# The last stage of a graph-attention and experts kernel, worked in three parts of its nodes

## What was changed

The pulled rows are taken in three parts of 12, 12 and 8 tiles. For each part VectorE masks, merges, normalizes, ranks, gates, sums and hands over to the store before it begins the next, and ScalarE gates the last 4 tiles of each part. The merge of the clamped edges and b2 on the first 16 tiles move ahead of the fourth group of the scan; b2 on the others is added inside parts 1 and 2. The expert units are spread as 0, 5, 5 and 3 ahead of the four groups, and 4 are left behind the scan. The branch around a second window, which this input doesn't take, now lies ahead of the first part on VectorE and ScalarE.

```diff
-EXPERTS_FIRST, EXPERTS_COUNTING, EXPERTS_SCANNING = 9, 1, 4
+EXPERTS_FIRST, EXPERTS_COUNTING, EXPERTS_SCANNING = 9, 1, (0, 5, 5, 3)
...
-FIRST_PULLED = 24
...
-RESULT_VEC, RESULT_ACT = ((0, 12), (12, 23)), (23, 32)
+
+PARTS = ((0, 12), (12, 24), (24, 32))
+ACT_GATED = (4, 4, 4)
...
+B2_FIRST = 16
+VEC_FIRST, VEC_TURN = 59, 67
...
+        pulled_late = hid.rearrange("p x t -> p (x t)")[:, 0:NT * SROW].rearrange("p (t s) -> p t s", t=NT)
...
-            for n, (a, b) in enumerate(RESULT_VEC + (RESULT_ACT,)):
+            for n, (a, b) in enumerate(PARTS):
                 sp.wait_ge(S("result"), n + 1)
                 sp.dma_start(view[:, a:b], h2[:, a:b, :]).then_inc(S("stored"), 16)
-            sp.wait_ge(S("stored"), 16 * (len(RESULT_VEC) + 1))
+            sp.wait_ge(S("stored"), 16 * len(PARTS))
...
+                    to = pulled_late if later else pulled
+                    pool.indirect_dma_start(out=to[:, t, :], out_offset=None, in_=d_seg,
                                             in_offset=bass.IndirectOffsetOnAxis(i_end[:, t:t + 1], 0))\
-                        .then_inc(S(f"pulled_in{t // FIRST_PULLED}"), 16)
+                        .then_inc(S(f"pulled_in{sum(t >= b for _, b in PARTS)}"), 16)
                 wait("turn_done", every(i, 1, 1))
 
...
+            def fade_of(ready, value):
+                act.wait_ge(S(ready), value)
+                return act.activation(fade[:], fade[:], ACT.Exp)
+
             def window(i, first=False):
 
                 for q in range(GROUPS):
-                    if first and 0 < q < GROUPS - 1:
-                        for _ in range(EXPERTS_SCANNING):
+                    if first:
+                        for _ in range(EXPERTS_SCANNING[q]):
                             next(expert_work, None)
+                    if first and q == GROUPS - 1:
+                        fade_of("fade_shift", 1).then_inc(S("faded"), 1)
                     act.wait_ge(S("shift_ready"), every(i, GROUPS, q + 1))
...
-                    act.wait_ge(S("fade_shift"), 1)
-                    act.activation(fade[:], fade[:], ACT.Exp).then_inc(S("faded"), 1)
                     for _ in expert_work:
                         pass
-                for n in range(2):
-                    act.wait_ge(S("fade_shift"), every(i, 2, 2 + n))
-                    act.activation(fade[:], fade[:], ACT.Exp).then_inc(S("act_scan"), 1)
+                    fade_of("fade_shift", 2).then_inc(S("act_scan"), 1)
+                else:
+                    for n in range(2):
+                        fade_of("fade_shift", every(i, 2, 1 + n)).then_inc(S("act_scan"), 1)
 
...
+            for n, (a, b) in enumerate(PARTS):
+                act.wait_ge(S("part_shift"), n + 1)
+                act.activation(fade[:, :, a:b], fade[:, :, a:b], ACT.Exp).then_inc(S("part_faded"), 1)
+                act.wait_ge(S("part_var"), n + 1)
+                act.activation(gate[:, 2, a:b], gate[:, 1, a:b], ACT.Sqrt).then_inc(S("root_ready"), 1)
+                act.wait_ge(S("soft_shift"), n + 1)
+                act.activation(gate[:, 8:12, a:b], gate[:, 8:12, a:b], ACT.Exp).then_inc(S("soft_exp"), 1)
+                act.wait_ge(S("gates_ready"), n + 1)
+                for t in range(b - ACT_GATED[n], b):
+                    for x in range(NE_EXP):
+                        y = y_exp[:, t, x * D:(x + 1) * D]
+                        last = act.activation(y, y, ACT.Copy, scale=gate[:, 8 + x, t:t + 1])
+                last.then_inc(S("act_gated"), 1)
...
-                for _ in range((GROUPS - 2) * EXPERTS_SCANNING):
+                for _ in range(sum(EXPERTS_SCANNING)):
...
+            def merge(part, sent, value, t=slice(0, NT), ready="fade_shift"):
+
+                m, s_ = part[:, t, 0:HEADS], s5(part[:, t, HEADS:SROW])
+                then(TT(new_m[:, t], acc_m[:, t], m, ALU.max))
+                TT(fade[:, 0, t], acc_m[:, t], new_m[:, t], ALU.subtract)
+                TT(fade[:, 1, t], m, new_m[:, t], ALU.subtract).then_inc(S(ready), 1)
...
+                    if not later and q == GROUPS - 1:
+                        clamped_part()
+                        add_b2(slice(0, B2_FIRST))
...
-                if not later:
-                    clamped_part()
...
-                merge(carried, "act_scan", every(i, ACT_TURN, GROUPS + 2))
-                if not later:
-                    add_b2(slice(0, NT))
-                for n, tiles in enumerate((slice(0, FIRST_PULLED), slice(FIRST_PULLED, NT))):
-                    size = tiles.stop - tiles.start
-                    dve.wait_ge(S(f"pulled_in{n}"), every(i, 16 * size, 16 * size))
-                    masked(pulled[:, tiles], nonempty[:, tiles], tiles)
-                merge(pulled, "act_scan", every(i, ACT_TURN, GROUPS + 3))
+                merge(carried, "act_scan", every(i, ACT_TURN, GROUPS + 1 if later else GROUPS + 2))
+                if later:
+                    for n, (a, b) in enumerate(PARTS):
+                        dve.wait_ge(S(f"pulled_in{n}"), every(i, 16 * (b - a), 16 * (b - a)))
+                    masked(pulled_late, nonempty_late[:], slice(0, NT))
...
+            for n, (a, b) in enumerate(PARTS):
+                t, size = slice(a, b), b - a
+                dve.wait_ge(S(f"pulled_in{n}"), 16 * size)
+                masked(pulled[:, t], nonempty[:, t], t)
+                merge(pulled, "part_faded", n + 1, t, "part_shift")
+                A_, A2, den = agg[:, t], agg2[:, t], new_m[:, t]
+                mean, var, root = gate[:, 0, t], gate[:, 1, t], gate[:, 2, t]
+                score, soft, rank = gate[:, 4:8, t], gate[:, 8:12, t], gate[:, 12:16, t]
+                by_node = lambda v: v.rearrange("p e t -> p t e")
+                all_x = lambda v: v.unsqueeze(1).to_broadcast([P, NE_EXP, size])
...
+                if a < B2_FIRST < b:
+                    add_b2(slice(B2_FIRST, b))
+                elif a >= B2_FIRST:
+                    add_b2(t)
+                dve.wait_ge(S("root_ready"), n + 1)
...
+                own_t, y_own = tiles_of((a, b - ACT_GATED[n]))
+                then(TT(y_own, y_own, tall(gate[:, 8:12, own_t].rearrange("p e t -> p t e"), D), ALU.mult))
+                dve.wait_ge(S("act_gated"), n + 1)
+                _, y4 = tiles_of((a, b))
                 for x in range(NE_EXP):
                     ins = TT(h2[:, t], h2[:, t], y4[:, :, x, :], ALU.add)
                     if x < NE_EXP - 1:
```

More of the change, by code:

```diff
@@ L66 @@
 OOB = 1e6
-N_VAR = 3 * NG + 1
 ACT_TURN = GROUPS + 3
-EXPERTS_FIRST, EXPERTS_COUNTING, EXPERTS_SCANNING = 9, 1, 4
+EXPERTS_FIRST, EXPERTS_COUNTING, EXPERTS_SCANNING = 9, 1, (0, 5, 5, 3)
 COLUMNS = 768
@@ L86 @@
 FIRST_FILLS, FILLS = (0, 1), (2, 2, 3, 5)
-RESULT_VEC, RESULT_ACT = ((0, 12), (12, 23)), (23, 32)
+PARTS = ((0, 12), (12, 24), (24, 32))
+ACT_GATED = (4, 4, 4)
 VEC_HIST, VEC_MORE = 5, 6
 VEC_SORT = 92
-VEC_TURN = 71
+B2_FIRST = 16
+VEC_FIRST, VEC_TURN = 59, 67
 F32 = mybir.dt.float32
@@ L249, in build @@
         i_start, i_end = sb("i_start", [P, NT], I32), sb("i_end", [P, NT], I32)
-        nonempty = sb("nonempty", [P, NT])
+        nonempty, nonempty_late = sb("nonempty", [P, NT]), sb("nonempty_late", [P, NT])
         i_first = sb("i_first", [P, 1], I32)
@@ L490, in _, with window @@
             pool.wait_ge(S("zero_written"), 16)
-            def window(i):
+            def window(i, later=False):
                 def wait(name, value):
@@ L524, in window, with later_window @@
                             .then_inc(S("carry_scattered"), 16)
-                    pool.indirect_dma_start(out=pulled[:, t, :], out_offset=None, in_=d_seg,
+                    to = pulled_late if later else pulled
+                    pool.indirect_dma_start(out=to[:, t, :], out_offset=None, in_=d_seg,
                                             in_offset=bass.IndirectOffsetOnAxis(i_end[:, t:t + 1], 0))\
-                        .then_inc(S(f"pulled_in{t // FIRST_PULLED}"), 16)
+                        .then_inc(S(f"pulled_in{sum(t >= b for _, b in PARTS)}"), 16)
                 wait("turn_done", every(i, 1, 1))
+            def later_window(i):
+                pool.wait_ge(S("y_read"), 2 * NG)
+                window(i, True)
             window(0)
-            further(pool, 2, window)
+            further(pool, 2, later_window)
         @block.scalar
@@ L1294, in _ @@
             s5 = lambda v: v.rearrange("p t (h c) -> p t h c", h=HEADS)
[L1296 to L1301, removed]
+            def merge(part, sent, value, t=slice(0, NT), ready="fade_shift"):
[3 more added lines that the diff above has]
+                TT(fade[:, 1, t], m, new_m[:, t], ALU.subtract).then_inc(S(ready), 1)
                 dve.wait_ge(S(sent), value)
[L1303 to L1306, removed]
+                then(dve.tensor_copy(acc_m[:, t], new_m[:, t]))
+                then(TT(acc_s[:, t], acc_s[:, t], tall(fade[:, 0, t], 1 + NE_EXP), ALU.mult))
+                then(TT(s_, s_, tall(fade[:, 1, t], 1 + NE_EXP), ALU.mult))
```

(86 more changed lines are left out.)

## The program it belongs to

```python
def ffn(x):                                  # x: layernorm of the stream h
    h = (x @ W_gat).reshape(M, 4, 4)         # 4 heads, 4 experts
    e = leaky_relu(a_src[src] + a_dst[dst])
    e_max = segment_max(e, dst)
    ee = exp(e - e_max[dst])
    alpha = ee / (segment_sum(ee, dst)[dst] + 1e-16)
    agg = segment_sum(h[src] * alpha[:, :, None], dst) + b_gat
    scores = (layernorm(agg) * ln_gamma + ln_beta).reshape(M, 4, 4).mean(1)
    topk_s, topk_i = top_k(scores, 2)
    w = softmax(topk_s)
    for ei in range(4):
        g = where(topk_i == ei, w, 0).sum(-1)
        out = out + g * (gelu(x @ W1[ei] + b1[ei]) @ W2[ei] + b2[ei])
    return out
h = h + ffn(layernorm(h))                    # the kernel's output
```

## Baseline

| what | value |
|---|---|
| time, median of 3 runs | 954.97 us |
| time of the profiled execution | 953.68 us |
| its span | 951.9 us |
| VectorE busy | 539.9 us (57%) |
| TensorE busy (matmuls) | 568.2 us (60%) |
| ScalarE busy | 177.2 us (19%) |
| VectorE in the stretch 860 to 880 us | 0.00 us |
| VectorE in the stretch 900 to 940 us | 34.98 us |

### Its profile

The page is one execution under the profiler, slowest core; times in us unless marked ns, Lnnn a source line. Parts: engine busy times, 40 slices in busy tenths (PEclk is TensorE's granted clock), DMA queues, the critical chain, the costliest instruction groups (busy, mean ns, idle before and its releaser), DMA issues.

```text
span 951.9 us, 7340 instructions
## 1 busy us (share of the span) xinstructions
PE 568.2 (60%) x2215; PEld 380.9 (40%) x2215; DVE 539.9 (57%) x1945; ACT 177.2 (19%) x300; POOL 299.1 (31%) x292
## 2 busy tenths in 40 slices
PE   2659697989797979969001943211049997354400
PEld 1236464755565655646001632100137674123300
DVE  3599989886667777934111543111168506660288
ACT  2513222323232324211000000000000013220213
POOL 3242324222222020207774027777600000066000
DMA  5000020000000000011110000011000000120001
GB/s 178 7 1 6 0 53 0 8 1 8 3 6 3 1 2 1 3 23 14 8 8 5 1 1 3 5 8 8 7 0 1 1 2 31 41 32 9 1 2 44
DMA packets 27875, 12.82 MB, mean 13 GB/s; under 512 B 21850, under 2 KB 25769, under 8 KB 27442
## 3 DMA queue, kind: packets, MB, share of 16 engines
q1 hardware_dynamic: 20466, 9.37, 3.8%
q0 software_dynamic: 7360, 2.89, 3.1%
HBM read 7.89 MB, written 5.02 MB: 14 GB/s over the span
## 4 chain that ended last, share of the span: by engine, by line
PE 37%; DVE 31%; issue 19%; another core or an unknown queue 4%; ACT 3%; POOL 3%; DMA 2%; SPq 1%; DVEq 0%; POOLq 0%; ACTq 0%
PE ps L743 10%; PE ps L823 9%; DVE arena L1274 8%; PE ps L781 6%; PE ps L837 2%; PE ps L806 2%; PE ps L848 2%; POOL stat L455 2%; PE ps L706 2%; PE ps L803 1%; ACT arena L547 1%; PE ps L732 1%; DVE h L1574 1%; DVE h L1113 1%
## 5 line engine op out<-in xcount | busy, mean ns | idle before, releaser
L823 PE MATMUL ps<-arena 128*128 128x128 bf16 x450 | 115.9, 430 | 151.7 <-remote 95.6
L823 PEld LDWEIGHTS ps<-arena 128*128 128x128 bf16 x450 | 77.7, 174 | 192.0 <-issue 119.9
L743 PE MATMUL ps<-arena 128*128 128x65 f32 x512 | 115.4, 417 | 48.0 <-POOL arena L461 30.0
L743 PEld LDWEIGHTS ps<-arena 128*128 128x128 f32 x512 | 112.2, 332 | 68.6 <-POOL arena L461 34.3
L511 POOL DMA_INDIRECT arena<-d_tab,si x132 | 125.0, 947 | 40.3 <-issue 40.3
L547 ACT ACTIVATE arena<-ps 128x512 f32<-128x512 f32 (+2 forms) x161 | 89.8, 584 | 249.6 <-PE ps L837 99.1
L1274 DVE TENSOR_SCALAR arena<-tb 128x128 bf16<-128x128 bf16 (+1 forms) x448 | 57.1, 201 | 91.5 <-issue 91.5
L455 POOL TENSOR_TENSOR stat<-stat,half 128x4 f32<-128x4 f32 x24 | 32.5, 1356 | 207.7 <-DVE stat L1075 207.7
L1274 DVE TENSOR_SCALAR arena<-lb 128x128 bf16<-128x128 bf16 (+1 forms) x448 | 55.3, 207 | 71.8 <-issue 65.4
L848 PE MATMUL ps<-w_outp,arena 128*128 128x64 f32 x256 | 57.5, 411 | 44.1 <-issue 40.6
L525 POOL DMA_INDIRECT arena<-d_seg,i_end x32 | 30.7, 960 | 159.3 <-DMA d_seg<-arena 149.8
(11 more groups left out here) (276 smaller groups left out, 696.5 us busy)
## 6 DMA issues: line engine op xcount, KB each, us to landing
arena<-d_tab,si POOLq DMA_INDIRECT x132
arena<-in_src SPq DMA_DIRECT2D x1, 1024.0 KB
arena<-in_dst SPq DMA_DIRECT2D x1, 1024.0 KB
d_blocks<-key_a SPq DMA_DIRECT2D x1, 1024.0 KB
d_seg<-arena SPq DMA_DIRECT2D x2, 480.0 KB, 2.5
arena<-in_h_q,q_idx POOLq DMA_INDIRECT x32, 2.6
d_ad<-a_dst,i_start POOLq DMA_INDIRECT x32
arena<-d_seg,i_end POOLq DMA_INDIRECT x32
```

The costliest lines, as they stand in the source:

```text
L743: last = pe.matmul(ps[:, 2 + m, j * (D + 1):(j + 1) * (D + 1)], att[:, b % 2, j, m, :], vals[:, b % 2, h, :], start=True, stop=True)
L823: ins = pe.matmul(ps[:, bank_, 0:P], lo[:, f::n], hi[:, f::n], start=first and f == 0, stop=last and f == n - 1)
```

## A guess before measuring

Behind the scan the kernel was taken as bound by VectorE and what it waits for. Parts from 883, 60 us of them and 3 for the last store gave 946 of span; 1 to 2 added, likeliest 948 us, range 936 to 968.

## Timing with the edit

The kernel now needs 2.7% more time.

With the change the kernel takes 979.36 us (median of 9 runs, 977.5 to 983.14), beside 954.94 us before: 1.0269 times as long, 95% interval 1.025 to 1.0287. The profiled execution has a span of 978.9 us, beside 951.9.

A forecast was written before the change was run, and what follows sets the result against it.

The forecast's parts named there:

- The step that failed: VectorE behind the scan: carried merge finished near 880 us, branch of 2.8 us passed, never short of rows from 883.
- The sum: End of the kernel: 883 + 60 for the three parts + 3 for the last store is 946 against 952 of span.
- small operations cost on 12 tiles nearly what they cost on 32: VectorE's three parts: some 45 small operations cost nearly as much on 12 tiles, so parts need about 20, 21, 19 us.
- The way to the other side: Branch among the pulls: engine code not arriving holds part 0 until about 900, time 963 us; chance of slower overall 0.37.
- Work moved ahead of the pulls: Ahead of the last scan group: clamped merge and half of b2, plus spread experts, start the pulls 22 us later, near 858.
- The terms that the forecast names: Delay of the pulls: clamped merge about 10 us, b2 8.70 / 2, an extra expert unit ahead of the second group about 3.
- its 22: Start of GpSimd's pulls: estimated 22 us later than before, near 858 us, with their end near 900.

## Afterwards

### Why the prediction was wrong

Forecast were 948 us, faster by 0.7%, in a range of 936 to 968; measured were 979.36 us, slower by 2.7%.

**Main cause.** The carried merge got its exponential only behind the last pull, so none of the three passes ran beside the pulls. On ScalarE that exponential stands behind the last two expert evacuations, and TensorE's products for them came very slowly while GpSimd's pulls ran: the last 16 matmuls took 22.4 us (evacuations at 882.64 and 905.06) where they take 3.4 without pulls beside them (872.17 and 875.58, in a run that held the pulls back). VectorE stood still for 30.66 us, from 876.8 to 907.4. With all experts ahead of the fourth scan group the exponential came at once, part 0 ran beside the pulls, and the time fell from 979.36 to 963.73 us. In the profiled pair the exponential ends 9.3 us later than before, counted from the store of the first scan group, and from there to the end it takes 71.5 us in place of 54.8. Together that is 26 us, beside 24.4 of measured loss. The slow products are not new: the kernel before lost some 18 us to them (its evacuations at 878.40 and 882.01, where 860.4 and 863.8 would be the pace of its next group). They cost some 25 with the change, and those 7 us more are most of the 9.3; the rest of the loss is the three passes, which found nothing to run beside.

**The step that failed** was that VectorE would finish the carried merge near 880 and begin part 0 at 883. The rows arrived for that (875.93), but the merge ended at 910.2 and part 0 began at 913.2, 30 us late. The sum took the exponential as free when asked for and left out that four expert units stood ahead of it in ScalarE's order. Of the 30.7 us of wait some 25 are the slow products: the last evacuation came at 905.06, where 879.9 would be the pace of the run that held the pulls back (7.1 us behind the start of its matmuls). The other 5 to 6 us are the expert units themselves. Without the whole wait the span would be 948 by subtraction, beside 946 in the sum; no run shows that.

**What held.** The pulls start at 858.8 (forecast 858) and end at 899.8 (900). The branch costs 2.9 us, and the parts take 20.2, 22.6 and 20.1 us (20, 21 and 19). That small operations cost on 12 tiles nearly what they cost on 32 was too strong: from the mask to the gates, without b2, VectorE needed 12.4 us on 12 tiles and 19.6 on 32. Still, three such passes came to 36 us, 16 more than one, and with one part in place of three the kernel took 967.34 us. So even the forecast gain was small. The three passes need 16.7 us more behind the exponential than the single pass, and only overlap can repay that. No variant that was run beat the kernel before; the best were 0.6% slower.

**The way to the other side** was seen, but in the wrong place and too small. It read ScalarE's wait of 21.8 us in the trace of before as code that doesn't arrive during pulls, let it strike at the branch, released part 0 near 900, and came to 963. It was TensorE's products that were late: in the run with the pulls held back the same evacuations followed their matmuls at once. With the experts early ScalarE's exponential ran beside the pulls as soon as it was asked for (884.08), so its code did arrive, and the branch took 2.8 to 2.9 us in every run where it can be seen, with pulls beside it too. And they lay ahead of the merge, so that the exponential, the rest of the merge and the branch still followed.

**Work moved ahead of the pulls** delayed them as forecast, by 22.3 us counted from the store of the first scan group: 10.3 for the clamped merge, 4.4 for b2 and 7.6 for two groups that wait longer for their exponentials. The terms that the forecast names come to some 17, so the rest of its 22 was a fair guess. What the delay costs was put at nothing, and no run isolates it. With the three parts alone, the clamped merge, half of b2 and the experts back in their old places, the pulls started 22.3 us sooner, the exponential came 19.1 us sooner than with the change, and the kernel took 963.19 us, still 0.6% slower than before. VectorE stood still there for 29.7 us, of which only 6 to 7 are slow products; most is for expert units that were still ahead of the exponential. So by this estimate the order of ScalarE's work alone forbids the overlap there.

What stays open is why the slow stretch begins when it does. Before the change it caught the expert products of the last group but one. With the three parts alone, whose work up to there is nearly the same, it began one group of experts later. One difference is on record: b2 on 16 tiles ran beside the pulls there, and one pull took 5.01 us. Whether that matters, no run shows.

### What to carry to other kernels

Before a stage is cut into parts to overlap with transfers, list what each part waits for on every engine in program order: a short exponential behind a queue of expert evacuations made all the overlap impossible here. Price the extra passes (16.7 us here) and ask how much earlier the first pass must start to repay them. A wait on an engine whose input is long recorded as done is a warning about the producer, and here it came back in every order that left expert products beside the pulls, for some 6 to 25 us.

### What the hardware showed

While GpSimd issues a long run of indirect transfers, one per 1.25 us, other engines can fall to a slow, even pace. TensorE needed 1.40 us for each pair of weight load and matmul (22.4 / 16); VectorE, alone, started one small operation per 0.70 us in the run that held the pulls back. In the gather stage of the kernel before, where both worked, VectorE started one operation per 1.40 us and TensorE needed 2.76 us per pair (44.1 / 16, from the first two evacuations of this timeline):

```profile
453.19 0.60 ACT L632 ACTIVATE y_exp<-ps 128x512 f32<-128x512 f32 x1 [12.51 <-remote]
...
467.87 0.20 DVE L1274 TENSOR_SCALAR arena<-tb 128x132 bf16<-128x132 bf16 x1 [1.20 <-issue]
...
469.27 0.20 DVE L1274 TENSOR_SCALAR arena<-tb 128x132 bf16<-128x132 bf16 x1 [1.20 <-issue]
...
497.30 0.60 ACT L632 ACTIVATE y_exp<-ps 128x512 f32<-128x512 f32 x1 [43.51 <-remote]
...
502.96 0.60 ACT L547 ACTIVATE arena<-ps 128x512 f32<-128x512 f32 x1 [5.06 <-remote]
...
508.50 0.60 ACT L547 ACTIVATE arena<-ps 128x512 f32<-128x512 f32 x1 [4.94 <-remote]
```

The last two evacuations wait for two matmuls each and come 5.66 and 5.54 us apart, again some 2.8 us per pair. So the wait grows with the count of TensorE's instructions. Whether the matmuls are late or only the word that they are done, the trace doesn't tell, as their records show the usual pace.

Counted together (one operation of VectorE per 1.40 us and two instructions of TensorE per 2.76 us) that is again about one instruction per 0.70 us, as if one shared server handed out the turns; that is a picture and not a finding. The slow pace doesn't begin with the first transfer: with the change the first pull starts at 858.8, and expert products complete on time until 872. It also outlasts the last one, which was issued by 899.8, while the products went on until 905. In the run with the experts early VectorE did all of part 0 beside the pulls at full pace. So how much work is under way seems to matter, but no run isolates that, nor which resource is shared, nor whether the recording of the instructions has a part in it.

The Trainium skill ("SBUF — State Buffer", section "SBUF: two separate sides") says that TensorE and ScalarE never wait for another engine at their ports, and that a transfer can't be slowed by a compute operation or the reverse. The measurement shows 16 of TensorE's products taking 22.4 us beside transfers and 3.4 without; whether a port is what they wait for, no run here shows.
